# Decoder kernel: an unread product behind every value tile of the first unit, folds by transposes, and ten image maxima after the routing

## The edit

A product of the bf16 identity with 512 columns of the first queries is issued behind each of the 51 value tiles, into a PSUM bank whose content nobody reads. The fold of a unit's sums transposes four 128 x 128 blocks, and VectorE then copies one part of them and adds the other before it divides; before, four products with an 18-column matrix of ones and zeros did transposition and addition in one. TensorE's next fold waits for the addition, not the division. The matrix and its load are gone. Of the 13 image maxima, three instead of six are taken ahead of the routing.

```diff
@@ attention, tensor: fold
-                pe.wait_ge(divided, u)
+                pe.wait_ge(folded, u)
             pe.wait_ge(sums_out, u + 1)
             for qt in range(4):
-                ins = nc.tensor.matmul(FOLD[:, qt * W2:(qt + 1) * W2], x.ao[:, u, qt * P:(qt + 1) * P], x.heads[:], start=True, stop=True)
+                ins = nc.tensor.transpose(FOLD[:, qt * P:(qt + 1) * P], x.ao[:, u, qt * P:(qt + 1) * P], m.ident[:])
             ins.then_inc(fold_ps, 1)
@@ attention, tensor: ticks of the first unit
             next_tick()
             if n < KT:
                 value_tile(n)
+                nc.tensor.matmul(S[2], m.identb[:], x.first[:, 0, :], start=True, stop=True)
             if n % 5 == 1 and EARLY_KEYS + n // 5 < NC:
                 keys.project(pe, EARLY_KEYS + n // 5)
@@ attention, vector: fold
-            s4 = FOLD[:, 0:4 * W2].rearrange("p (c h k) -> p c h k", c=4, h=2)
+            o = FOLD.rearrange("p (c s k) -> p c s k", c=4, s=4)
+            s4 = odd[:, u % 2].rearrange("p (c h) k -> p c h k", h=2)
+            m.dve(dve, nc.vector.tensor_copy(s4, o[:, :, 2:4, 0:HD + 1]))
+            nc.vector.tensor_tensor(s4, s4, o[:, :, 0:2, 0:HD + 1], ALU.add).then_inc(folded, 1)
+            dve.wait_ge(folded, u + 1)
             r = rec[:, u % 2, :]
-            m.dve(dve, nc.vector.reciprocal(r.unsqueeze(2), FOLD[:, 0:4 * W2].rearrange("p (e k) -> p e k", k=HD + 1)[:, :, HD:HD + 1]))
+            m.dve(dve, nc.vector.reciprocal(r.unsqueeze(2), odd[:, u % 2, :, HD:HD + 1]))
@@ middle, vector
             ln1.vector(dve)
-            layers.maxima(dve, 0, 0, 6)
+            layers.maxima(dve, 0, 0, 3)
             tables.rates(dve)
...
-            layers.maxima(dve, 0, 6, n_chunks)
+            layers.maxima(dve, 0, 3, n_chunks)
```

More of the change, by code:

```diff
@@ L629, in __init__ @@
         self.warm = sb("warm", [P, 2])
-        self.heads = sb("heads", [P, 2 * (HD + 1)])
         self.wq0, self.cols0, self.first = sb("wq0", [P, P]), sb("cols0", [P, 3]), sb("first", [P, 2, HALF], BF16)
@@ L792, in sync @@
         for dst, src in ((m.padm, "c_pad"), (x.wv, "ca_wv"), (x.wq, "ca_wq"), (x.wq0, "ca_wq0"), (x.cols0, "ca_cols0"), (x.bq, "ca_bq"), (x.wo, "ca_wo"),
-                         (x.bo, "ca_bo"), (x.heads, "c_heads")):
+                         (x.bo, "ca_bo")):
             sp.dma_start(dst[:], a[src]).then_inc(x.w_in, 16)
@@ L982, in attention @@
     mt = sb("mt", [16, P], BF16)
-    rec = sb("rec", [P, 2, 8])
-    W2 = 2 * (HD + 1)
+    odd, rec = sb("odd", [P, 2, 8, HD + 1]), sb("rec", [P, 2, 8])
     att = sb("att", [P, TT, P])
@@ L988, in attention @@
     (q_ps, q_full, q_top, q_low, v_ps, v_sb, v_ones, scores, probs, values, max_ps, max_done,
-     hl_ready, rows_in, sums_out, atr, fold_ps, top_ready, divided) = (m.sem("at_" + n) for n in (
+     hl_ready, rows_in, sums_out, atr, fold_ps, folded, divided, top_ready) = (m.sem("at_" + n) for n in (
          "q_ps", "q_full", "q_top", "q_low", "v_ps", "v_sb", "v_ones", "scores", "probs",
-         "values", "max_ps", "max_done", "hl_ready", "rows_in", "sums_out", "atr", "fold_ps", "top_ready", "divided"))
+         "values", "max_ps", "max_done", "hl_ready", "rows_in", "sums_out", "atr", "fold_ps", "folded", "divided", "top_ready"))
     acp = [m.sem(f"at_acp{i}") for i in range(2)]
@@ L1157, in value_tile @@
             if t == 0:
-                pe.wait_ge(x.w_in, 144)
+                pe.wait_ge(x.w_in, 128)
             if t % 4 == 0:
@@ L1302, in split_queries @@
             nc.vector.tensor_tensor(x.qp[:, 2, c], q_rest[:, hf, :], x.qp[:, 1, c], ALU.subtract).then_inc(q_low, 1)
-        dve.wait_ge(x.w_in, 144)
+        dve.wait_ge(x.w_in, 128)
         dve.wait_ge(q0_full, 2)
@@ L2876, in layout @@
         "c_fold": np.tile(np.eye(64, dtype=f), (2, 2)),
-        "c_heads": np.tile(np.eye(64, dtype=f)[:, [*range(HD + 1), *range(32, 33 + HD)]], (2, 1)),
         "va_bf1": i["L1_xattn_b_f1"].reshape(4, P).T, "va_bf2": np.broadcast_to(i["L1_xattn_b_f2"], (P, P)),
```

## The computation

```python
# first cross-attention
q, k, v = x @ wq.T + bq, y @ wk.T + bk, y @ wv.T + bv       # 16 heads of 8
score = einsum('bhqd,bhkd->bhqk', q, k) / sqrt(8)
out = einsum('bhqk,bhkd->bhqd', softmax(score), v)          # over 6404 keys
x = layernorm(x + out @ wo.T + bo)
# first feed-forward: routing by the largest probability of 8 experts
p = softmax(x @ gate_w); e = argmax(p); w = max(p)
out = sum over e of where(e == sel, w, 0) * (gelu(x @ w1[e] + b1[e]) @ w2[e] + b2[e])
# second cross-attention: each linear map rounds its input to 8 bits
i_scale = max(max(abs(x)), 1e-8) / 127                       # over the whole tensor
```

## Baseline

| | |
|---|---|
| time, median of 3 runs | 1789.76 us (1784.25 to 1792.02) |
| the profiled execution: its time, its span | 1791.97 us, 1790.2 us |
| mean granted TensorE clock | 0.951 |
| TensorE (PE) busy | 1674.9 us, 94% |
| VectorE (DVE) busy | 1471.8 us, 82% |
| ScalarE (ACT) busy | 1219.0 us, 68% |
| granted clock in tenths, 40 slices of 44.8 us | 9658999999999999999999999998999889999999699 |

### One profiled run, no edit

One profiled execution on the slowest core, in us unless ns is written; L12 is line 12 of the kernel. 1 busy time (PEld: TensorE's weight loads), 2 busy tenths in 40 slices (PEclk: granted clock), 3 DMA queues, 4 the chain that ended last, 5 costly groups with the idle time before them and its releaser, 6 DMA issues. The chain is left out here.

```text
span 1790.2 us, 33512 instructions
## 1 busy us (share of the span) xinstructions
PE 1674.9 (94%) x13265; PEld 542.7 (30%) x13270; DVE 1471.8 (82%) x1759; ACT 1219.0 (68%) x2136; POOL 278.2 (16%) x250
## 2 busy tenths in 40 slices
PE   7899999999999999999999998999789989899698
PEld 3342222222222222222222234334433323232343
DVE  5889999999999999999999748694786676775645
ACT  3328999999999999999999985653353323234422
POOL 2410000000000000000000011604334334346000
PEclk9658999999999999999999998999889999999699
DMA  4104011020020200201130003120100000000010
GB/s 102 22 9 50 14 16 16 2 29 2 6 25 2 29 3 1 30 2 19 18 79 2 2 1 95 36 72 1 47 1 1 1 1 1 1 21 1 6 31 28
DMA packets 23861, 36.80 MB, mean 21 GB/s; under 512 B 6652, under 2 KB 18526, under 8 KB 22927
## 3 DMA queue, kind: packets, MB, share of 16 engines
q1 hardware_dynamic: 23704, 34.66, 10.2%
HBM read 22.56 MB, written 0.52 MB: 13 GB/s over the span
## 5 line engine op out<-in xcount | busy, mean ns | idle before, releaser
L1277 DVE TENSOR_REDUCE at_mx_sb<-ps 128x2 f32<-128x992 f32 (+1 forms) x832 | 922.2, 1181 | 19.0 <-PE ps L1073 16.7
L1262 ACT ACTIVATE ca_prob_sb<-ps 128x512 f32<-128x512 f32 x1632 | 883.3, 598 | 40.1 <-PE ps L1115 29.0
L1130 PE MATMUL ps<-ca_prob_sb,ca_vs_sb 128*32 128x256 f32 (+1 forms) x6320 | 527.2, 399 | 11.0 <-ACT ca_ao_sb L1214 7.3
L1073 PE MATMUL ps<-ca_ks_sb,ca_qs_sb 48*128 48x496 bf16 (+1 forms) x1664 | 323.3, 385 | 4.3 <-DVE at_mx_sb L1277 3.0
L1115 PE MATMUL ps<-ca_qs_sb,ca_ks_sb 50*128 50x512 bf16 x1632 | 316.0, 388 | 0.0
L2660 ACT ACTIVATE vl_prob_sb<-ps 128x1024 f32<-128x1024 f32 x104 | 104.8, 1008 | 199.9 <-PE ps L2545 194.0
L1130 PEld LDWEIGHTS ps<-ca_prob_sb,ca_vs_sb 128*32 128x32 f32 x6320 | 127.2, 108 | 339.1 <-ACT ca_prob_sb L1262 170.7
L1115 PEld LDWEIGHTS ps<-ca_qs_sb,ca_ks_sb 50*128 50x128 bf16 x1632 | 76.7, 93 | 325.8 <-ACT ca_prob_sb L1262 312.0
L2672 DVE TENSOR_REDUCE vl_mx_sb<-ps 128x2 f32<-128x1024 f32 (+1 forms) x112 | 126.4, 1146 | 54.5 <-PE ps L2523 54.0
L2777 POOL TENSOR_TENSOR vl_total_sb<-vl_total_sb,vl_prob_sb 128x512 f32<-128x512 f32 x96 | 135.3, 1410 | 155.4 <-ACT vl_prob_sb L2660 152.4
L1347 POOL CAST at_hl_sb<-at_top_sb 128x8 bf16<-128x8 f32 x16 | 3.1, 191 | 893.4 <-DVE at_top_sb L1284 893.4
(11 more groups left out here) (508 smaller groups left out, 1411.1 us busy)
## 6 DMA issues: line engine op xcount, KB each, us to landing
ca_ks_sb<-im_work_sb SPq DMA_DIRECT2D x14, 306.0 KB
mi_weights_sb<-m_w SPq DMA_DIRECT2D x16, 256.0 KB, 3.1
ca_ks_sb<-im_work_sb SPq DMA_DIRECT2D x14, 204.0 KB
im_work_sb<-ctx_T SPq DMA_DIRECT2D x1, 2401.5 KB, 13.4
mi_even_sb<-c_even SPq DMA_DIRECT2D x1, 2048.0 KB, 10.0
mi_anchors_sb<-c_odd SPq DMA_DIRECT2D x1, 2048.0 KB, 7.9
mi_anchors_sb<-c_odd_back SPq DMA_DIRECT2D x1, 2048.0 KB, 7.9
ca_ao_sb<-ctx_rows SPq DMA_DIRECT2D x3, 576.0 KB, 12.1
```

Of the source, the lines that this page charges most:

```text
L1073: ins = nc.tensor.matmul(A[s % 2][:, h, 0:width], x.qs[64 * h:64 * h + SPLIT_ROWS, g, hf * HALF + qt * P:hf * HALF + (qt + 1) * P], x.ks[g ...
L1130: ins = nc.tensor.matmul(PV[32 * k:32 * k + 32, cols], vs[:, v:v + 32], x.prob[:, (n0 + 2 * (t % 2) + h) % PROBS, cols], start=t < 2 and p ...
L1262: nc.scalar.activation(x.prob[:, n % PROBS, :], score_bank(u, e), ACT.Exp, scale=scale).then_inc(probs, 1)
L1277: nc.vector.tensor_reduce(mx[:, u % 2].rearrange("p (h t) c -> p h t c", h=2)[:, :, qt, c:c + 1], A[s % 2][:, :, 0:width], AX.X, ALU.max). ...
```

## Timing with the edit

Change in run time: +0.5%.

The changed kernel takes 1793.97 us (median of 20 runs, 1788.18 to 1800.42), the kernel before 1783.73 us (median of 20 runs, 1777.77 to 1792.24). The ratio is 1.005, with a 95% interval of 1.0035 to 1.0066: slower by about 9 us (the medians lie 10.2 us apart). The kernel before was profiled in an execution of 1791.97 us, well above its median, and in it the part ahead of the change took 4.9 us longer than in the profile after (the first tick, the first of the score maxima, starts at 56.20 us there, not at about 53, and at 51.31 us in the changed kernel); therefore the two spans look alike, and stages are compared here from their own starts.

A forecast was written before the change was run, and what follows sets the result against it. TensorE at half clock was taken to set the pace in the first unit's 52 ticks. Savings of 7 + 1 + 1.6 + 1.2, some 11 us off 1789.8, gave 1779 us, range 1772 to 1798.

The forecast's parts named there:

- The step that failed: First unit's ticks: the added product likely keeps TensorE's clock at 2.4 GHz, as at 3.28 of 4 us busy.
- What a tick takes at full clock: First unit's score maxima: a tick falls from 1.247 to about 1.11 us if the clock holds at 2.4 GHz.
- The gain that hung on it: First unit's ticks: 0.14 us saved on some 50 ticks, 7 us, key projections between them included.
- the start of the second unit: Start of the second unit: may give another 1 us.
- The slower side: First unit's ticks: clock stays at half, product costs 0.42 us in 51 ticks, 21 us; about 1808 us; chance of slower 0.18.
- The folds: Last unit: 1.04 us each falls to 0.90; 15 give 2 us, less 0.4 for VectorE's last copy and add.
- The routing: Routing waits behind six maxima; three fewer free 1.8 us, of which ScalarE's table load leaves about 1.2 us.

## Looking back

### Why the prediction was wrong

**The main cause.** The unread product lengthened the first unit's ticks (the 52 score maxima, beside which the value tiles are made) because TensorE's clock fell to half all the same: at that clock a tick with the product takes 1.68 us, against 1.247 without. With the product put alone into the kernel before, the stretch from the first tick to the first exponential went from 81.64 to 97.55 us and the kernel from 1784.43 to 1800.37 us; with the product alone taken out of the changed kernel the stretch was 81.65 us again and the kernel took 1781.12 us.

**The step that failed.** The prediction took it as likely that the product keeps the clock at 2.4 GHz, since with the product a tick has about the busy share at which the clock stayed at 1.00 in the last unit (3.28 of 4 us). The share was no safe sign: in the first ticks of the kernel before TensorE was busy in a larger one, 2.49 and then 2.56 of 3 us, with no wait over 0.31 us, and the clock fell to 0.50 at about 63 us. That the product can hold the clock was right; two kinds of gap were overlooked. In the changed kernel the clock held at 1.00 through the first ticks, then TensorE waited 1.99 us for VectorE, which was splitting the queries (three passes over them) between two reduces, and 3 us later the clock was 0.50. With thirteen more products in the two places where VectorE splits, one product behind every other value tile as before, the clock held until a value tile waited 1.39 us for ScalarE to free its bank, and fell at 91 us. With sixteen more ahead of three value tiles that waited so, it stayed at 1.00 to the last value tile; the stretch took 72.33 us, and the kernel, with the folds and the moved maxima in it, 1768.77 us against 1786.19 for the kernel before. The Trainium skill, in "TensorE: Matmul & The Clock Gate", section "HAM oscillation — how this bites in real kernels", says that idle gaps of TensorE bring the lower clock back and that each one is paid for again. The traces agree in kind: two falls here stand within 3 us behind a wait, of 1.99 and 1.39 us; the gaps in that section's example are longer waits, for DMA, and the fall in the kernel before had no such wait ahead of it. The prediction had both gaps within reach: the splits stand in the code between the reduces, and VectorE's bound there was even used in its sum; and in the trace of the kernel before a value tile waits 1.26 us for its bank, at 101.75 us.

**Why it did not recover.** From 71 to 140 us the changed kernel's TensorE is shown busy for 68.16 of 69 us with a granted clock of 0.50. With three products behind each value tile the clock came back from its dip by itself (0.83 in 100 to 110 us, 1.00 in the next 10 us). So one product was enough to hold the higher level in an unbroken stream, and too little to win it back.

**What a tick takes at full clock** was said rightly: 1.11 us predicted, 1.093 us with both kinds of gap filled. The gain that hung on it, 7 us, came out as 9.3 us there, though not all ticks had been at half clock before: 7 of the 51 value tiles ran ahead of the fall. The 1 us expected from the start of the second unit is not settled: from the first exponential to the copy of the last but one unit's sums the changed kernel took 2.14 us less than the kernel before, but with the product alone put in it took 0.80 us less, and with it alone taken out 1.20 us less.

**The slower side.** The prediction gave 1808 us for a clock that stays at half: 0.42 us more in each of 51 ticks. A tick did grow by 1.68 - 1.247 = 0.43 us, but the clock was still high in the first 14 us of the ticks, in which 10 of the 51 products ran; at 0.43 us the other 41 make 17.6 us, and the stretch grew by 15.8 us and not by 21. The folds then gave back more than was reckoned, and the sum had started from 1789.8 us, where the median of 20 runs of the kernel before is 1783.73. So the kernel ended at 1793.97 us, inside the stated range but slower than the kernel before. That it lies inside is luck as far as the ticks go: with the product alone put into the kernel before it took 1800.37 us.

**The folds** were right in kind and too small: 2 us predicted for 15 of them, 6.1 us measured (58.39 to 52.30 us in the last unit). The price of four transposes was taken as half of eight other transposes, 0.90 us, but these ran behind the last unit, where the granted clock was 0.56 over the eight; in the last unit, at a clock of 1.00, four take 0.66 us, against 1.07 us for the four products. The step of the last unit went from 2.53 to 2.12 us, which is about what ScalarE's four exponentials need (2.06 us). The Trainium skill, in "TensorE: Matmul & The Clock Gate", section "Terms", names a transpose mode that is 4 times faster for fp32 data. The trace agrees in direction, with a factor of 1.6 for the four: the 64 transposes are 64 matmul records with weight loads of 140 ns, the 64 products had been 128 records with loads of 192 ns; no run here compares a product and a transpose of one shape. VectorE's added copy and add took 0.53 us at the last fold, near the predicted 0.4, and the shorter transposes gave 0.41 of it back: from the start of the last value products to that of the next transposes it took 4.61 us, 4.49 before.

**The routing** did not come 1.2 us earlier. From the sum ahead of the norm to the copy of the routing weights it took 17.13 us before and 17.22 us after: VectorE had three maxima less, but the routing product took 3.42 us at a clock of 0.50 where it had taken 1.85 at 1.00, and VectorE waited 1.89 us for it. In the changed kernel with more products in the query splits alone, that product took 1.85 us, and the same stretch 15.68 us, so the gain is there when the clock is. Whether the moved maxima bring the lower clock there is open: of the five profiles with three maxima ahead three have it, and neither of the two with six. From that sum to the end the kernel took 711.1 us before and 707.7 us after; the five profiles with three maxima ahead range from 704.6 to 709.9 us, the two with six show 711.1 and 711.3, and how much of this is the moved maxima is open too: no run moved them alone.

### What to carry to other kernels

Here a product that nobody reads held TensorE's clock only where no gap was left. Look for the waits of TensorE itself in the stretch (another engine's side work between two hand-overs, a bank not yet copied out), and put filling there, where TensorE would wait anyway, as well as in every step. If a gap remains, the filling may be paid at half speed in every later step: one product per tile cost 15.8 us with two kinds of gap open, and with both filled the same stretch took 9.3 us less than without any product. Don't read from the busy share alone whether the clock will hold. Price an instruction from a row at the clock at which it will run.

### What the runs showed of the hardware that was not expected

- With the query splits filled, a wait of TensorE of 1.39 us, 6 us behind one of 0.44 us, was followed at once by the lower clock (0.81 from 90 to 92 us, then 0.50), and the clock then stayed low for all of the remaining ticks although from 100 to 130 us TensorE was shown busy 9.6 to 10 of 10 us.
- The busy share that a profile shows did not tell the level: 3.28 of 4 us went with 1.00 in the last unit, 2.49 and 2.56 of 3 us in the first ticks of the kernel before were followed by 0.50, and 68.16 of 69 us in the changed kernel stayed at 0.50.
- The level is not a matter of the steady tick alone. The same tick with one product ran at 1.00 for some 20 us in a row with both kinds of gap filled (100 to 120 us) and at 0.50 for over 60 us in the changed kernel.
- The part ahead of the ticks, which the change does not touch, took from 51.3 to 57.2 us in the seven profiles. In the profile of the kernel before, the four products that spread the first rows took 1.88 us from 18.52 us on, in the profile after 1.03 us from 18.17 us on. The products there ran at about half speed until some 26 us in the one and not in the other, while the granted clock is given as 1.00 in both; the reason is open. A difference of some us between two single profiles can lie there.
